# Router logits from the output projection and from the first layer norm's transposed x

## The chip, the core and the metric

The kernel runs on one core of a Trainium2 chip. The metric is device time in microseconds for one call, as the median of several runs. Engine names: PE is TensorE, PEld its weight loads, DVE is VectorE, ACT is ScalarE, POOL is GpSimd, SP is SyncE, which issues most DMAs.

## What is computed

A block with cross attention and a mixture of experts, for 2 x 1024 tokens of width 256, 16 heads of width 16, a context of 154 rows for each batch element, and 8 experts:

```python
x = x + attention(layernorm(x), ctx, mask) @ Wproj + bproj   # softmax with one extra zero logit
n = layernorm(x)                                  # 2048 rows
logits = n @ router_w.T                           # 8 experts
probs = softmax(logits); e = argmax(probs); p = max(probs)
pos = rank of the row among the rows of expert e  # capacity 384
h = gelu(n[rows of e] @ w1[e] + b1[e])            # 256 -> 1024
x = x + p * (h @ w2[e] + b2[e])                   # scattered back to the rows
```

## The kernel before

**Stages.** The tokens are four chunks c of 512, each of four tiles t of 128. `STAGES` lists the order that every engine follows for its own part: a start (layer norm, keys, first projections), then `scan` of chunk 0 (the maxima of the scores, TensorE into VectorE), then four mixes, a tail, and the experts. Mix c computes the scores of chunk c (20 units, `scores`), their exponentials on ScalarE (`exponentials`, L1160), the products with the values (`values`), the scan of chunk c+1, and for chunk c-1 the second half's division, the projection (`fold`) and the routing. `schedule()` writes this order out by hand: the mixes are divided into 21 slots each, counted through, and the tables `SCANS_AT` to `SLOT_AT` give each step its slot. Within a slot the rank orders the steps. Each engine works through the same list and does its part of each step; it never goes ahead of a step that waits.

**The maxima.** After a scan VectorE joins the maxima (L1373), PE transposes them (L857), ScalarE writes them, negated, and SP sends them by DMA into the queries' tile `qs` (L509). The first score of a chunk waits for that DMA.

**The routing.** For each tile `fold` multiplies the attention with `wp_sb` on PE (L932), VectorE adds the result to `xr` (which holds x and the bias already, L1405) and takes statistics of it (L1407, L1409); POOL makes the reciprocal deviation (`std_x1`, L693, L695). Then `route_steps` gives `xn2` (VectorE normalises the tile, L1417), `nT` (PE transposes it, L915; ScalarE copies it, L1166), `logits` (PE multiplies it with the router, L922; VectorE copies eight columns, L1425) and, once for a chunk, `pick` in three parts: maximum and difference (L1432, L1434), the chosen expert (L1441 to L1452), the sum of the exponentials and its reciprocal (L1455, L1457). ScalarE takes the exponentials between (`likely`, L1170). `place` and `slot` turn the choice into row numbers; `store_rows` sends the rows to DRAM once the reciprocal is there (L512 to L516).

**The tail.** After the last values of chunk 3 `tail_steps` does divide, fold and routing tile by tile; then `fill` makes the row numbers, POOL gathers the experts' rows (L737), and the first expert starts.

**Small banks.** The transposes, projections and logits share two PSUM banks (`small_bank`), used in turn in the order of `small_jobs()`; job n waits until the reader of job n-2 is done (`open_small`).

## Time and profile before

| what | us |
|---|---|
| median of 3 runs | 345.23 |
| the three runs | 343.53, 345.23, 345.63 |
| the profiled execution | 341.62 |
| its span, first to last instruction | 339.9 |
| PE busy in it | 289.9 |
| DVE busy | 231.3 |
| ACT busy | 174.6 |
| POOL busy | 148.2 |

Instructions of one engine overlap, so the sum of their durations is more than their busy time, and a matmul's cost is better read as the distance from its start to the next start. An idle engine costs nothing unless something waits for it. In the rows below a line in order of time gives start, duration, engine, line, operation, output and inputs with shapes, and in brackets the idle time before it with what ended it. x4 at the end of such a line says that it stands for four instructions in a row.

### The profile page before, as it was taken

Reading aid. Unit: us, or ns where it says so; the run is one execution under the profiler, and the core shown is the slowest. Engines: PE = TensorE matmul, PEld = TensorE weight load, DVE = VectorE, ACT = ScalarE, POOL = GpSimd, SP = SyncE. Lnnn points to the kernel's source line nnn. Section 1 sums busy time; section 2 is a strip of 40 time slices with the busy share of each in tenths; the row PEclk is TensorE's granted clock in tenths of the full one; section 3 lists DMA queues with packets and bytes.
Section 4 is the critical chain, followed back from the end, with each engine's and each line's share of the span. In section 5 each row is a group of like instructions: output and inputs, shape, how many; then the busy total and the mean of one; then the engine's idle time right before and its main releaser. Section 6 shows DMA issues by size and latency. Waiting matters only on the chain.

```text
span 339.9 us, 5559 instructions
## 1 busy us (share of the span) xinstructions
PE 289.9 (85%) x1836; PEld 205.1 (60%) x1836; DVE 231.3 (68%) x600; ACT 174.6 (51%) x307; POOL 148.2 (44%) x184
## 2 busy tenths in 40 slices
PE   2889799999999999996997730899999999999770
PEld 1446344444547355543463520799999999999770
DVE  6869878677987487759678663768474765556550
ACT  6364244444245442542465122498795987685650
POOL 7899704400140001000100308538989888745642
PEclk9999999999999999999999655599999999999996
DMA  8927789012480483003005535545554866611000
GB/s 229 278 54 214 181 196 287 0 30 62 160 161 2 143 223 72 1 2 129 2 0 174 198 126 177 143 171 172 173 155 174 268 219 171 195 27 37 5 18 12
DMA packets 32981, 42.84 MB, mean 126 GB/s; under 512 B 6275, under 2 KB 24215, under 8 KB 32945
## 3 DMA queue, kind: packets, MB, share of 16 engines
q1 hardware_dynamic: 30641, 37.24, 37.4%
q0 software_dynamic: 2304, 5.14, 5.2%
q8 instruction: 20, 0.33, 0.4%
q14 instruction: 16, 0.13, 0.1%
HBM read 31.22 MB, written 12.22 MB: 128 GB/s over the span
## 4 chain that ended last, share of the span: by engine, by line
PE 77%; DVE 12%; DMA 3%; issue 3%; ACT 2%; POOL 1%; SPq 0%; DVEq 0%; POOLq 0%; ACTq 0%
PE bank L1042 17%; PE bank L1055 14%; PE bank L880 5%; PE bank L904 5%; PE bank L907 4%; PE bank L932 4%; PE bank L843 4%; PE bank L844 4%; PE bank L883 4%; PE bank L788 3%; PE bank L922 2%; DMA xg<-rows,tok_load 2%; PE bank L887 2%; DVE ot L1386 2%; PE bank L1032 2%
## 5 line engine op out<-in xcount | busy, mean ns | idle before, releaser
L1160 ACT ACTIVATE pt<-bank 128x512 f32<-128x512 f32 x80 | 47.2, 598 | 64.6 <-PE bank L883 53.5
L693 POOL TENSOR_SCALAR var<-xr 128x1 f32<-128x1 f32 (+1 forms) x7 | 1.9, 264 | 115.2 <-DVE xr L1409 115.2
L1363 DVE TENSOR_REDUCE mx<-bank 128x4 f32<-128x512 f32 x64 | 41.6, 683 | 9.4 <-PE bank L844 8.7
L1261 ACT ACTIVATE h<-bank,b1T 128x256 f32<-128x256 f32 (+1 forms) x64 | 34.5, 539 | 23.7 <-PE bank L1042 23.6
L730 POOL TENSOR_TENSOR w_lo<-w_sb,w_hi 128x512 fp32r<-128x512 f32 x28 | 35.2, 1291 | 20.5 <-ACT w_hi L1268 20.4
L1055 PE MATMUL bank<-w_hi,h_hi 128*128 128x256 f32 x136 | 39.8, 293 | 0.0
L1055 PE MATMUL bank<-w_lo,h_hi 128*128 128x256 f32 x136 | 38.3, 282 | 0.0
L1055 PE MATMUL bank<-w_hi,h_lo 128*128 128x256 f32 x136 | 38.3, 281 | 0.0
L1620 DVE TENSOR_TENSOR h_lo<-h,h_hi 128x256 fp32r<-128x256 f32 (+1 forms) x64 | 29.7, 472 | 10.8 <-ACT h_hi L1262 9.6
L883 PE MATMUL bank<-qs,ks_main 128*128 128x512 f32 x64 | 36.8, 582 | 0.0
L737 POOL DMA_INDIRECT xg<-rows,tok_load x24 | 29.3, 1222 | 16.5 <-DVE tok_load L1525 9.5
L844 PE MATMUL bank<-kd_hi,q_hi 128*128 128x512 f32 x64 | 35.0, 583 | 0.0
L1262 ACT ACTIVATE h_hi<-bank,b1T 128x256 fp32r<-128x256 f32 (+1 forms) x64 | 34.5, 540 | 0.0
L880 PE MATMUL bank<-maskT,identb 128*128 128x512 bf16 x80 | 30.7, 384 | 3.6 <-issue 2.1
L750 POOL DMA_INDIRECT out_dram<-xg,tok_store x24 | 28.0, 1167 | 10.4 <-issue 6.2
L1042 PE MATMUL bank<-gT_hi,w_hi 128*128 128x256 f32 (+1 forms) x128 | 29.5, 313 | 3.5 <-DVE xg L1612 2.2
L1042 PE MATMUL bank<-gT_lo,w_hi 128*128 128x256 f32 (+1 forms) x128 | 29.2, 311 | 0.0
L1042 PE MATMUL bank<-gT_hi,w_lo 128*128 128x256 f32 (+1 forms) x128 | 29.1, 309 | 0.0
L1612 DVE SCALAR_TENSOR_TENSOR xg<-bank,xg 128x256 f32<-128x256 f32 x24 | 11.1, 482 | 24.4 <-PE bank L1055 24.3
L1055 PEld LDWEIGHTS bank<-w_hi,h_hi 128*128 128x128 f32 x136 | 25.8, 190 | 0.1
L1055 PEld LDWEIGHTS bank<-w_hi,h_lo 128*128 128x128 f32 x136 | 25.7, 189 | 0.0
L1055 PEld LDWEIGHTS bank<-w_lo,h_hi 128*128 128x128 f32 x136 | 25.7, 189 | 0.0
(181 smaller groups left out, 653.3 us busy)
## 6 DMA issues: line engine op xcount, KB each, us to landing
w_sb<-in_L_ffn_w_dram SPq DMA_DIRECT2D x16, 1024.0 KB, 5.8
qs<-q_dram SPq DMA_DIRECT2D x12, 512.0 KB, 7.1
rows<-xr SPq DMA_DIRECT2D x4, 520.0 KB, 3.3
xr<-in_x_dram SPq DMA_DIRECT2D x4, 512.0 KB, 5.2
q_dram<-q_hi SPq DMA_DIRECT2D x4, 512.0 KB, 2.8
q_dram<-q_lo SPq DMA_DIRECT2D x4, 512.0 KB, 3.7
out_dram<-xr SPq DMA_DIRECT2D x4, 512.0 KB, 4.2
ks_main<-k_dram SPq DMA_DIRECT2D x12, 64.0 KB, 2.1
```

The source lines that it names most:

```text
L730: p.tensor_tensor(w2_lo[e % 2][:, fs, :], w2_sb[e % 2][:, fs, :], w2_hi[e % 2][:, fs, :].bitcast(F32), ALU.subtract).then_inc(w2lo_made, 1)
L737: p.indirect_dma_start(xg[:, j, :], None, rows, bass.IndirectOffsetOnAxis(ap=tok_load[:, j:j + 1], axis=0), bounds_check=NTOK - 1, oob_is_ ...
L844: ins = mm(ps[:, :], q_hi[c % 2][:, half, tok_], kd_hi[:, half, 4 * h4:4 * h4 + 4, 0:P], start=False, stop=True)
L880: mm(ps[:, :], identb[:, :], maskT[c % 2][:, 0 if a is not None else 1, :], start=True, stop=False)
L883: ins = mm(ps[:, :], ks_main[b][:, g, a, :], qs[c % 2][:, g, :], start=False, stop=True)
L1042: ins = mm(ps[:, 0:width], w_[s][:, k, chunk], g_[:, s, k, 0:width], start=(n == 0), stop=(n == 3 * KC - 1))
L1055: ins = mm(ps[:, 0:D], h_[:, f, tile_], w_[s][:, f, :], start=False, stop=(f == FC - 1 and n == 2))
L1160: a.activation(pt[:, n % UN, :], st_bank[n % 2][:, :], ACT.Exp, scale=SCALE).then_inc(exp_done, 1)
L1261: a.activation(h32[:, f % HB, 0:width], h_bank[f % 4][:, 0:width], ACT.Gelu, bias=b_)
L1262: a.activation(h_hi[:, f, 0:width], h_bank[f % 4][:, 0:width], ACT.Gelu, bias=b_).then_inc(h_made, 1)
L1363: v.tensor_reduce(mx[:, t, 4 * u:4 * u + 4], scan_bank(c, n)[:, :].rearrange("p (h m) -> p h m", h=4), AX_X, ALU.max).then_inc(scan_read, 1)
L1620: v.tensor_tensor(h_lo[:, f, 0:width], h32[:, f % HB, 0:width], h_hi[:, f, 0:width].bitcast(F32), ALU.subtract).then_inc(hlo_made, 1)
```

## The change

The mean of the router's rows is subtracted from them once (`center`). With that the logits of a tile are (x1 times the centred router) times the tile's reciprocal deviation, and x1 is x + bias + attention @ Wproj. The three parts of x1 are multiplied with the router separately:

- Wproj times the router becomes eight more columns of `wp_sb` (`turn_w` transposes Wproj and the bias, `fuse` multiplies; bias times router goes to `cb`). `fold` then makes 264 columns instead of 256, and the last eight are the attention's part.
- x times the router comes from the first layer norm's transposed tile `xT`: `side` multiplies the router (filled up to 32 rows with zeros) with `xT`, four tiles into four groups of 32 partitions; `side_turn` transposes the result, and VectorE multiplies it with the first deviation `std1`, which POOL makes. `side_bias` on POOL adds `cb`.
- VectorE adds both in `fold`. `xn2`, `nT` and `logits` are gone. The reciprocal deviation is multiplied in `pick` after the difference to the maximum (`scaled`), and the exponentials are taken of that.

The slot tables are changed with it. The core of the diff:

```diff
-VALUES_AT = ([4, 8, 10, 15, 18, 20],
-            [7, 7, 10, 14, 20, 21],
-            [5, 10, 10, 19, 19, 20],
-            [3, 9, 10, 16, 19, 19])
+VALUES_AT = ([4, 8, 10, 14, 18, 20],
+            [7, 7, 10, 15, 20, 21],
+            [5, 10, 10, 19, 20, 20],
+            [4, 8, 12, 15, 21, 21])
...
-ROUTE_AT = (32, 31, 31)
+ROUTE_AT = (33, 29, 33)
-MAX_AT = (18, 20, 19)
+MAX_AT = (18, 19, 19)
+TURN_W_AT = (0, 0)
+FUSE_AT = 1
+SIDE_AT = (4, 14, 22)
+SIDE_TURN_AT = (5, 15, 23)
...
-            for i in range(5 + TT):
-                for step, _, j in route_steps(c, i):
-                    at(t0 + ROUTE_AT[c] + i, 4, step, c, j)
+            for i in range(3):
+                at(t0 + ROUTE_AT[c] + i, 4, "pick", c, i)
...
-    between = {4: ("small", 0, 0), 7: ("mask", 0, 0), 10: ("turn", 1, 0), 14: ("mask", 1, 0)}
+    between = {1: [("center", 0, 0)], 4: [("small", 0, 0)], 6: [("side", 0, 0)], 7: [("mask", 0, 0)], 9: [("side_turn", 0, 0)],
+               10: [("turn", 1, 0)], 14: [("mask", 1, 0)]}
...
             steps += [("divide", c, (1, n, i)) for n in range(3)]
-        if 1 <= i < 1 + TT:
+        if i:
             steps += [("fold", c, i - 1), ("std", c, i - 1)]
-        steps += route_steps(c, i - 2)
-    return steps + [("place", c, 0), ("slot", c, 0)]
+    return steps + [("pick", c, i) for i in range(3)] + [("place", c, 0), ("slot", c, 0)]
...
+                pool.wait_ge(std_made, c + 1)
+                p.tensor_tensor(std1[:, c * TT:(c + 1) * TT], var[:, :], rstd[:, :], ALU.mult).then_inc(dev_made, 1)
...
+            def side_bias(c):
+
+                pool.wait_ge(small_act, act_count(("fuse", 0)))
+                pool.wait_ge(small_dve, dve_count(("side_turn", c)))
+                sl = slice(c * TT, (c + 1) * TT)
+                p.tensor_tensor(sides[:, sl, :], sides[:, sl, :], cb[:, :].unsqueeze(1).to_broadcast([P, TT, E]), ALU.add).then_inc(side_made, 1)
...
+            def turn_w(n):
+
+                if n == 0:
+                    pe.wait_ge(l_small, 64)
+                ps = open_small(("turn_w", n))
                 for k in range(KC):
-                    ins = tr(ps[:, k * P:(k + 1) * P], xn2[:, t % 2, k * P:(k + 1) * P], ident[:, :])
+                    for a in range(KC if n == 0 else 1):
+                        from_ = wp_sb[:, a, k * P:(k + 1) * P] if n == 0 else bp_sb[:, k * P:(k + 1) * P]
+                        c0 = (KC * k + a) * P
+                        ins = tr(ps[:, c0:c0 + P], from_, ident[:, :])
                 ins.then_inc(small_full, 1)
 
-            def logits(c, t):
-                pe.wait_ge(small_act, act_count(("nT", c, t)))
-                ps = open_small(("logits", c, t))
+            def fuse():
+
+                pe.wait_ge(small_act, act_count(("turn_w", 1)))
+                ps = open_small(("fuse", 0))
+                for a in range(KC + 1):
+                    for k in range(KC):
+                        ins = mm(ps[:, a * E:(a + 1) * E], wpT[:, k, a, :], rT[:, k, 0:E], start=(k == 0), stop=(k == KC - 1))
+                ins.then_inc(small_full, 1)
+
+            def side_(c):
+
+                pe.wait_ge(small_act, act_count(("rT",)))
+                pe.wait_ge(small_act, act_count(("xT", c, KC - 1)))
+                ps = open_small(("side", c))
                 for k in range(KC):
-                    ins = mm(ps[:, 0:E], xn2T[:, t, k, :], rT[:, k, :], start=(k == 0), stop=(k == KC - 1))
+                    for t in range(TT):
+                        ins = mm(ps[RP * t:RP * (t + 1), 0:P], rT[:, k, :], xT[:, k, t * P:(t + 1) * P], start=(k == 0), stop=(k == KC - 1),
+                                 skip_group_check=True)
                 ins.then_inc(small_full, 1)
+
+            def side_turn(c):
+                pe.wait_ge(small_act, act_count(("side", c)))
+                ps = open_small(("side_turn", c))
+                tr(ps[:, 0:P], side[:, :], ident[:, :]).then_inc(small_full, 1)
 
...
-                    ins = mm(ps[:, 0:D], att[:, k, t * P:(t + 1) * P], wp_sb[:, k, :], start=(k == 0), stop=(k == KC - 1))
+                    ins = mm(ps[:, 0:D + E], att[:, k, t * P:(t + 1) * P], wp_sb[:, k, :], start=(k == 0), stop=(k == KC - 1))
...
+                pe.wait_ge(centered, 1)
...
+            def turned_w(n):
+                ps = full(("turn_w", n))
+                if n == 0:
+                    a.activation(wpT[:, :, 0:KC, :], ps[:, :].rearrange("p (k a n) -> p k a n", k=KC, a=KC), ACT.Copy).then_inc(small_act, 1)
+                else:
+                    a.activation(wpT[:, :, KC, :], ps[:, :].rearrange("p (k a n) -> p k a n", k=KC, a=KC)[:, :, 0, :], ACT.Copy).then_inc(small_act, 1)
+
+            def fused():
+                ps = full(("fuse", 0))
+                a.activation(wp_sb[:, :, D:D + E], ps[:, 0:KC * E].rearrange("p (a e) -> p a e", e=E), ACT.Copy)
+                a.activation(cb[:, :], ps[:, KC * E:(KC + 1) * E], ACT.Copy).then_inc(small_act, 1)
+
+            def sided(c):
+                ps = full(("side", c))
                 if c:
-                    act.wait_ge(small_full, job_at[("logits", c - 1, t)] + 1)
-                a.activation(xn2T[:, t, :, :].rearrange("p k n -> p (k n)"), ps[:, 0:D], ACT.Copy).then_inc(small_act, 1)
+                    act.wait_ge(small_full, job_at[("side_turn", c - 1)] + 1)
+                a.activation(side[:, :], ps[:, 0:P], ACT.Copy).then_inc(small_act, 1)
 
             def likely(c):
-                act.wait_ge(below_made, c + 1)
-                a.activation(lex[:, :, :], below[:, :, :], ACT.Exp).then_inc(lex_made, 1)
+                act.wait_ge(scaled_made, c + 1)
+                a.activation(lex[:, :, :], scaled[:, :, :], ACT.Exp).then_inc(lex_made, 1)
 
...
                 if t == 0:
                     dve.wait_ge(xb_made, c + 1)
+                    dve.wait_ge(side_made, c + 1)
+                    if c:
+                        dve.wait_ge(gate_made, c)
+                        dve.wait_ge(onehot_made, c)
                 ps = full(("fold", c, t))
                 tt = c * TT + t
+                v.tensor_tensor(lg[:, t, :], ps[:, D:D + E], sides[:, tt, :], ALU.add)
                 v.tensor_tensor(xr[:, tt, 0:D], ps[:, 0:D], xr[:, tt, 0:D], ALU.add).then_inc(small_dve, 1)
                 dve.wait_ge(small_dve, dve_count(("fold", c, t)))
                 steps.up(v.bn_stats(stats1[:, t, :], xr[:, tt, 0:D]))
                 steps.settle()
                 v.bn_aggr(xr[:, tt, D:D + 2], stats1[:, t, :]).then_inc(x1_made, 1)
...
+            def center():
+                dve.wait_ge(l_small, 64)
+                steps.up(v.bn_stats(r_stats[:, :], r_sb[:, :]))
+                steps.settle()
+                steps.up(v.bn_aggr(r_mv[:, :], r_stats[:, :]))
+                steps.settle()
+                v.tensor_scalar(r_sb[:, :], r_sb[:, :], r_mv[:, 0:1], None, ALU.subtract).then_inc(centered, 1)
+
+            def side_turn(c):
+                ps = full(("side_turn", c))
+                dve.wait_ge(dev_made, c + 1)
+                sl = slice(c * TT, (c + 1) * TT)
+                v.tensor_tensor(sides[:, sl, :], ps[:, 0:P].rearrange("p (t j) -> p t j", j=RP)[:, :, 0:E],
+                                std1[:, sl].unsqueeze(2).to_broadcast([P, TT, E]), ALU.mult).then_inc(small_dve, 1)
 
...
+                    dve.wait_ge(rstd_made, (c + 1) * TT)
+                    v.tensor_tensor(scaled[:, :, :], below[:, :, :], xr[:, sl, D + 1].unsqueeze(2).to_broadcast([P, TT, E]),
+                                    ALU.mult).then_inc(scaled_made, 1)
...
```

## Rows read from the trace of the kernel before

**Rows 1.** Busy time by stretch: from:to, length, engines' busy us, PEclk, DMA share, GB/s.
```profile
...
40.50:152.90 112.40, 110.11 (x616) 55.54 (x616) 82.57 (x195) 48.41 (x91) 15.01 (x23) 1.00 0.40 107
152.90:181.90 29.00, 25.68 (x182) 13.44 (x183) 22.27 (x90) 12.93 (x25) 1.28 (x2) 1.00 0.12 39
181.90:189.90 8.00, 4.09 (x22) 2.39 (x21) 7.42 (x28) 4.10 (x3) 1.70 (x4) 0.99 0.95 326
189.90:215.50 25.60, 9.63 (x50) 7.42 (x50) 13.46 (x54) 5.76 (x9) 11.27 (x12) 0.50 0.42 133
215.50:339.90 124.40, 111.74 (x851) 110.38 (x851) 72.44 (x155) 84.98 (x155) 83.04 (x69) 0.95 0.42 130
...
```

**Rows 2.** Order of time, VectorE, in the tail.
```profile
...
183.28 0.47 DVE L1386 STREAM_TRANSPOSE ot<-bank 128x128 f32<-128x128 f32 x2
...
184.65 0.42 DVE L1405 TENSOR_TENSOR xr<-bank,xr 128x256 f32<-128x256 f32 x1
...
185.67 0.48 DVE L1386 STREAM_TRANSPOSE ot<-bank 128x128 f32<-128x128 f32 x2
...
192.23 0.42 DVE L1405 TENSOR_TENSOR xr<-bank,xr 128x256 f32<-128x256 f32 x1 [1.24 <-PE bank L932]
...
197.57 0.19 DVE L1432 TENSOR_REDUCE lmax<-lg 128x4 f32<-128x32 f32 x1
...
198.58 0.18 DVE L1455 TENSOR_REDUCE lsum<-lex 128x4 f32<-128x32 f32 x1
...
199.05 0.19 DVE L1495 TENSOR_TENSOR cum<-bank,onehot 128x32 f32<-128x32 f32 x1
199.16 0.18 DVE L1497 TENSOR_TENSOR ebs<-ebase,onehot 128x32 f32<-128x32 f32 x1
...
```

**Rows 3.** Order of time, PE, in the tail.
```profile
...
184.72 1.13 PE L932 MATMUL bank<-wp_sb,att 128*128 128x256 f32 x4 [0.17 <-DVE att L1398]
...
190.15 2.05 PE L932 MATMUL bank<-wp_sb,att 128*128 128x256 f32 x4 [1.29 <-DVE xr L1405]
...
195.49 1.85 PE L922 MATMUL bank<-rT,xn2T 128*128 128x8 f32 x8
...
```

**Rows 4.** Order of time, POOL: the reciprocal deviation of the last tile.
```profile
...
193.81 0.57 POOL L695 TENSOR_TENSOR xr<-var,neghalf 128x1 f32<-128x1 f32 x1
...
```

**Rows 5.** Order of time, PE, in mix 2: routing steps and what follows them.
```profile
...
100.45 0.38 PE L915 MATMUL bank<-ident,xn 128*128 128x128 f32 x2
100.67 0.38 PE L880 MATMUL bank<-maskT,identb 128*128 128x512 bf16 x1
...
102.43 0.51 PE L922 MATMUL bank<-rT,xn2T 128*128 128x8 f32 x4
102.80 0.38 PE L880 MATMUL bank<-maskT,identb 128*128 128x512 bf16 x1
...
```

**Rows 6.** Instructions by line and form: count, busy us, mean ns, idle before.
```profile
...
L1407 DVE BATCH_NORM_STATS2 stats<-xr 128x6 f32<-128x256 f32 x16 | 6.8, 428 | 0.5
...
L1417 DVE TENSOR_SCALAR xn<-xr 128x256 f32<-128x256 f32 x16 | 6.5, 414 | 2.0 <-POOL xr L695 1.6 <-PE bank L915 0.4
...
```

**Rows 7.** Order of time, PE: values in 32-column groups; full-width projections.
```profile
...
61.99 1.07 PE L904 MATMUL bank<-pt,v_main 128*32 128x512 f32 x8
62.99 0.39 PE L880 MATMUL bank<-maskT,identb 128*128 128x512 bf16 x1
...
73.28 3.59 PE L788 MATMUL bank<-xT,wq_sb 128*128 128x512 f32 x8
...
```

**Rows 8.** Order of time, PE: the first score of mix 3.
```profile
...
154.66 0.38 PE L880 MATMUL bank<-maskT,identb 128*128 128x512 bf16 x1 [1.81 <-issue]
...
```

**Rows 9.** Order of time, VectorE and PE: the first scan and the first score.
```profile
...
22.64 2.48 DVE L1363 TENSOR_REDUCE mx<-bank 128x4 f32<-128x512 f32 x4
...
34.91 0.23 DVE L1373 TENSOR_TENSOR mxx<-mx,mxr 128x64 f32<-128x64 f32 x1
...
40.53 0.38 PE L880 MATMUL bank<-maskT,identb 128*128 128x512 bf16 x1 [1.30 <-DMA qs<-nmT]
...
```

More of the change, by code:

```diff
@@ L207, in step_jobs @@
     for step, c, t in steps:
-        if step in ("fold", "logits", "place"):
+        if step in ("fold", "place"):
             jobs.append(((step, c, t), "dve"))
@@ L704, in run @@
                         std_x1(c, i)
+                    if step == "fuse" or (step == "side_turn" and c):
+                        side_bias(c)
             make_consts()
@@ L1430, in pick @@
                 if i == 0:
[L1431 removed]
+                    dve.wait_ge(small_dve, dve_count(("fold", c, TT - 1)))
                     steps.up(v.tensor_reduce(lmax[:, :], lg[:, :, :], AX_X, ALU.max))
@@ L1472, in run @@
                         fold(c, i)
-                    if step == "xn2":
-                        row(c, i)
-                    if step == "logits":
-                        logits(c, i)
+                    if step == "center":
+                        center()
+                    if step == "side_turn":
+                        side_turn(c)
                     if step == "pick":
```

128 lines of the change are left out of this document (63 added, 65 removed).

## The prediction

> **What bounds the kernel now.** I read four views, in this order. First the busy time by stretch, to cut the span into stages and see which engine fills each. From 40.5 to 152.9 us, while scores and scan share TensorE, PE is busy 110.1 of 112.4 us; from 152.9 to 181.9, the last chunk with no scan beside it, 25.7 of 29.0; from 181.9 to 215.5, the tail and the gather, only 13.7 of 33.6, mostly at half clock; after 215.5 the experts fill PE again [rows 1]. So a us of PE work taken from the second or third stage is worth about a us, and in the tail the order of single instructions counts. Second, VectorE and PE in order of time in the tail: this is the chain that the change cuts. Third, the start, where VectorE reads the first scan without a pause. Fourth, PE's neighbours of the removed instructions, which give their price as start-to-start distances (a matmul's own duration overlaps the next one's).
>
> **The tail, step by step.** Before, VectorE runs four divides and the first folds in turn: a divide takes 184.65 - 183.28 = 1.37 us, a fold 185.67 - 184.65 = 1.02 [rows 2]. The last fold's addition starts at 192.23, because PE's last projection starts at 190.15 and takes 2.05 us, where the one at 184.72 took 1.13 [rows 2, 3]. The clock explains this: it is 2.4 GHz until the last tenths before 189.9 (mean 0.99 over 8 us) and 1.2 GHz from there to 215.5 [rows 1]. Then come xn2, its transposes, the copies and the logits: the last two logits end at 195.49 + 1.85 = 197.34, and pick starts at 197.57 [rows 2, 3].
>
> After, none of that lies between the last fold and pick. Each fold gains one small VectorE addition of eight columns; of two small operations that don't wait for each other the second starts 199.16 - 199.05 = 0.11 us after the first [rows 2], so I take 0.10. xn2 rows no longer stand between folds and divides, and the last projection needs the bank of the second fold instead of the third's. So att of the last tile is made at 183.28 + 3 x 1.37 + 2 x (1.02 + 0.10) = 189.63, where the first summand is the start of the second divide. PE projects it at the half clock as before, 2.05 us: 191.68 (at the full clock 1.13: 190.76). VectorE's fold: 1.12, so pick starts at 192.80 instead of 197.57.
>
> From there the new chain is longer. Before, VectorE's lsum starts 198.58 - 197.57 = 1.01 after pick and the place chain's first product at 199.05, 1.48 after [rows 2]. After, `scaled` stands ahead of the exponential and waits for the reciprocal deviation from POOL. Before, that one ends at 193.81 + 0.57 = 194.38, 2.15 after the fold's addition at 192.23 [rows 2, 4]; so after at 191.68 + 0.10 + 2.15 = 193.93, slightly after pick's 1.01 (193.81). Then `scaled` 0.2, ScalarE's exponential and two handovers 0.35 (estimates from the small operations here, some 0.2 each), and 0.47 for lsum and reciprocal as before: the place chain starts at 194.95 instead of 199.05. Queued behind the wait for the exponential are place, slot and the row store, so it counts in full. **Gain of the tail: 4.1 us**; with the clock still full for the last projection 5.0; with 0.6 more of handovers 3.5. What follows (place, slot, row store, gather, first expert) keeps its order and its distances from that point, so it moves as a block. The row store leaves on the same signal, with the same distance to the gather. Chunk 2's row store leaves earlier, which takes its bytes out of the way of the expert weights.
>
> **The mixes (40.5 to 181.9).** Removed for each of 12 tiles: two transposes, 100.67 - 100.45 = 0.22 us, and a logits product, 102.80 - 102.43 = 0.37 [rows 5]. That is 0.59 x 4 = 2.36 us of PE in each of mixes 1, 2 and 3. VectorE's four xn2 rows (0.41 each, [rows 6]) and ScalarE's copies go too; both engines have slack here, so I price these at nothing, and what hides it is PE's full occupation; in the tail, where that cover is gone, they are part of the chain counted above.
>
> Added on PE: six transposes of weights and bias, at 0.22 / 2 = 0.11 each [rows 5], 0.65; the fused product, 6 matmuls, each in 2 records of 0.37 / 4 = 0.09 [rows 5], 1.1; for each chunk one transpose of the narrow product, 0.11; each projection eight columns wider, 1.13 x 8/256 = 0.03. The narrow product itself shows nowhere before: 8 matmuls, 16 records of 128 columns into four 32-column groups. In series it is 16 x 0.11 = 1.74 us, with the 0.11 of a transpose's record of 128 columns [rows 5]. The values have the same 32-column form: their 8 records of 512 columns take 1.07 us where 8 full-width records of 512 columns take 3.59 [rows 7], 3.4 times as long; by that ratio the narrow product is 0.5. I take 0.7, near the values row with something for records a quarter as long; 0.5 and 1.74 are the ends.
> The Trainium skill (TensorEngine Tiling (Array Packing), Key Properties) says that tiles run matmuls in parallel, and that changing the tiling mode drains TensorE, which speaks against many short visits to the mode, as this change makes. The rows show the parallel tiles and no drain: the score behind the values starts at 62.99, 1.00 us after their first record and inside their span [rows 7]. By the rule, with a drain as long as the whole pass the narrow product would cost 1.0 instead of 0.5; the sum above does without it.
>
> By mix: 0 gains 0.65 + 1.1 + 2 x 0.81 = +3.4; 1 has -2.36 + 0.12 = -2.25; 2 has chunk 3's narrow product, -2.36 + 0.81 + 0.12 = -1.4; 3 has -2.25. Sum -2.5. The new slot tables also put one values batch behind the last maxima's transposes in mix 2. Today PE stands 1.81 us there for the transfer of the maxima [rows 8]; a batch of 1.0 us [rows 7] covers half: -0.8. Against it: ScalarE's exponential of the route now waits for the end of pick's second step instead of its first, with the scores' exponentials queued behind; the step takes 1.0 us [rows 2], and PE has other work in mixes 1 and 2 but little in 3: +0.4, between 0 and 1 per mix. **Mixes: -2.9**, with ends at -3.9 (narrow product at 0.5, no hold) and +1.6 (in series, held, no gain at the maxima).
>
> **The start.** From 22.64 to 34.91 VectorE reads the first scan back to back, and the maxima made then go by DMA to the first score at 40.53, which waits for them [rows 9]. The change puts three operations on the router's eight rows into this chain: statistics 0.43, an aggregate and two handovers 0.2 (estimate: a fold's 1.02 holds an addition, such statistics and an aggregate), subtraction 0.41 [rows 2, 6], together 1.0; the loads they need were issued at the start and nobody was seen waiting for them. The narrow product's reading adds 0.2, and PE's second transposed x now needs a bank that VectorE frees only there, perhaps 0.15 net. No idle time of VectorE hides it. **Start: +1.35**, between 0.9 and 2.0. POOL's extra small products go unpriced: POOL stands for most of the mixes [rows 1], and the sums that wait on VectorE there have the next chunk's deviation queued behind them, two slots later.
>
> **Sum:** +1.35 - 2.9 - 4.1 = -5.65 us. The profiled execution took 341.62 us with a span of 339.9; it becomes 336.0. The median of the runs, 345.23, is 3.6 above the profiled one; I keep that distance: **339.6**. The experts' 124.4 us [rows 1] are unchanged in this sum.
>
> **Rivals.** *Same: the tail's gain is spent early.* Narrow products in series (+3.1 over three), held exponentials and the longer start leave the mixes at up to +1.6; with +2.0 at the start and -3.5 to -4.1 in the tail the net is 0.1 to -3.4: 341.8 to 345.3, say 343.5. For it speaks that mix 0 has no idle PE; against it that the values run side by side. *Slower: the clock falls in mix 3.* Losing 2.25 us of PE work there, in a stage that is already 89% busy, it could let PE go to 1.2 GHz before the tail. The mix itself saw no fall before, the tail did [rows 1]. Each us of PE work done at half clock costs another us; from 5.65 us of it on the gain is gone, and 11 us of it give 350.6. Against it: mix 3 loses time along with the work and keeps its mixture of scores, values and projections. The Trainium skill (TensorE: Matmul & The Clock Gate, Part 1) has the clock fall where activity lapses, and the trace agrees with the two levels and with a fall in the tail. *More: better than forecast.* If the last projection still gets the full clock, the groups overlap fully and nothing is held, -3.9, -5.0 and +0.9 give -8.0: 337.2. *The tail's saving is not handed on:* the gather also needs the rows in DRAM; but the store is released by the same point of the chain, so I give this no chance of its own.
>
> **Numbers.** The forecast as reasoned (337.9 to 341.7) 0.56, better than that 0.18, the same-rival 0.20, slower by the clock or by a wait I did not see 0.06. The range takes the bounds of the terms without the last rival: 336.0 to 343.3. About 1% (3.5 us) is what a measurement of this kernel can tell from no change: faster by more than that 0.74, within it 0.20, slower 0.06.
>
> **What would show it.** Right: first score 1 to 2 us later (near 41.9); no instruction between the last fold and pick in the tail, pick some 9.5 us after the start of the second divide instead of 14.3; PE in mix 0 longer by 3 to 4, mixes 1 and 3 shorter by 2; narrow products of 0.5 to 0.9 us a chunk. Wrong: narrow products near 1.7 us, ScalarE waiting on `scaled` while PE idles, a granted clock under 1.00 before the tail, or a first score near 43.

## The result and the profile after

The changed kernel takes 332.27 us (median of 4: 331.37, 332.00, 332.54, 332.88) against 344.38 for the kernel before (median of 4, the three runs known before and one of 342.08): ratio 0.970, 95% interval 0.9661 to 0.9739. Faster, as forecast, but by 12.1 us where 5.65 were forecast, and below the range that ended at 336.0. The profiled execution took 332.0 us with a span of 330.1, against 341.62 and 339.9. Three executions of a second, slower state (348.4 and 348.9 us of the kernel before, 346.4 of e10) stay out of all ratios and ranges below.

The first view is the busy time by stretch of the changed kernel: the four mixes, the tail up to the place chain, from there to the first expert, and the experts (start and end, length, busy time of PE, PEld, DVE, ACT, POOL, granted clock, DMA share, GB/s). It answers to [rows 1].

```profile
41.96:82.89 40.93, 39.74 (x246) 20.31 (x246) 27.84 (x64) 18.44 (x40) 8.42 (x15) 1.00 0.44 126
82.89:121.47 38.58, 38.21 (x205) 18.43 (x204) 29.95 (x73) 15.82 (x28) 5.54 (x9) 1.00 0.45 125
121.47:152.59 31.12, 31.12 (x192) 15.17 (x191) 23.32 (x56) 13.14 (x23) 1.52 (x3) 1.00 0.28 66
152.59:177.15 24.56, 23.14 (x157) 10.50 (x157) 20.54 (x87) 11.41 (x21) 1.27 (x2) 1.00 0.19 63
...
177.15:189.08 11.93, 5.36 (x35) 3.26 (x34) 10.45 (x44) 4.27 (x4) 3.20 (x8) 0.93 0.71 228
189.08:205.59 16.51, 2.19 (x14) 1.30 (x14) 8.72 (x35) 4.05 (x5) 9.59 (x8) 0.50 0.53 174
205.59:330.10 124.51, 112.05 (x851) 110.70 (x851) 73.96 (x155) 84.95 (x155) 78.91 (x69) 0.95 0.42 130
```

The same view of the kernel before, cut at its own mixes:

```profile
40.56:78.72 38.16, 36.96 (x194) 16.77 (x194) 26.66 (x61) 16.67 (x33) 8.28 (x13) 1.00 0.49 135
78.72:119.60 40.88, 40.46 (x230) 21.27 (x228) 31.24 (x76) 17.56 (x32) 5.39 (x8) 1.00 0.41 111
119.60:152.85 33.25, 32.66 (x199) 17.45 (x198) 24.62 (x58) 14.18 (x26) 1.27 (x2) 1.00 0.29 69
152.85:181.87 29.02, 25.65 (x182) 13.41 (x182) 22.27 (x90) 12.93 (x25) 1.28 (x2) 1.00 0.12 39
```

A mix here lasts from the end of the last values before it (mix 0: from the first score) to the end of its own last values. Beside the sum of the prediction:

| stretch | forecast | measured |
|---|---|---|
| start, to the first score | +1.35 | 41.96 - 40.56 = +1.40 |
| mixes 0 to 3 | -2.9 | 135.19 - 141.31 = -6.12 |
| tail, last values to place chain | -4.1 | 11.93 - 17.18 = -5.25 |
| place chain to the end | 0 | 141.02 - 140.85 = +0.17 |
| sum | -5.65 | -9.80 |

So 3.2 of the 4.2 us that the spans were better than forecast lie in the mixes, and 1.15 in the tail. The rest of the miss lies between a profiled execution and the median: the forecast kept 3.6 us between the two, and the changed kernel has 0.27.

The tail, VectorE in order of time, answers to [rows 2]:

```profile
178.57 0.47 DVE L1450 STREAM_TRANSPOSE ot<-bank 128x128 f32<-128x128 f32 x2
...
186.18 0.41 DVE L1474 TENSOR_TENSOR xr<-bank,xr 128x256 f32<-128x256 f32 x1
...
187.19 0.15 DVE L1500 TENSOR_REDUCE lmax<-lg 128x4 f32<-128x32 f32 x1
...
188.77 0.19 DVE L1526 TENSOR_REDUCE lsum<-lex 128x4 f32<-128x32 f32 x1 [0.29 <-ACT lex L1230]
...
189.08 0.18 DVE L1566 TENSOR_TENSOR cum<-bank,onehot 128x32 f32<-128x32 f32 x1
```

Pick starts 187.19 - 178.57 = 8.62 us after the start of the second divide, where before it was 14.3 and the forecast said 9.5 at the half clock and 8.6 at the full. The place chain follows 1.89 us after pick (forecast 2.15); VectorE waits there 0.29 us for the exponential. PE of the same kernel, in order of time, shows the narrow product behind a values batch, and that the last projection had the full clock:

```profile
49.93 1.07 PE L923 MATMUL bank<-pt,v_main 128*32 128x512 f32 x8
50.81 0.62 PE L958 MATMUL bank<-xT,rT 128*32 128x128 f32 x16
51.36 0.39 PE L899 MATMUL bank<-maskT,identb 128*128 128x512 bf16 x1
...
184.90 1.16 PE L974 MATMUL bank<-wp_sb,att 128*128 128x264 f32 x4 [1.21 <-DVE att L1462]
```

The last projection takes 1.16 us, not the 2.05 of [rows 3]. The narrow product's 16 records hold PE for 51.36 - 50.81 = 0.55 us, against 0.7 taken and 0.5 and 1.74 as ends: the groups run side by side.

The Trainium skill (TensorEngine Tiling (Array Packing), Key Properties) has a change of tiling mode drain TensorE. The prediction read no drain in [rows 7], but the distances show a small price, which agrees with the rule. A values batch holds PE for 62.99 - 61.99 = 1.00 us where a full-width product follows [rows 7], and for 50.81 - 49.93 = 0.88 where the narrow product of the same 32-column form does: leaving the form costs 0.12 us. A scan product holds PE for 0.50 to 0.51 us ahead of 32-column groups (122.82 to 123.33 ahead of a narrow product) and for 0.43 ahead of a full-width one (48.95 to 49.38): entering it costs some 0.08. Two of the three narrow products in the mixes stand behind a values batch and take over its way out, so they add 0.55 - 0.12 = 0.43 us; the third, between full-width products, adds 0.57 (123.33 to 123.90) and 0.08 on the way in, 0.65. The prediction's case for the rule, a drain as long as the whole pass, did not come.

### The profile page after: what moved, and what is told of

The parts are those of the page before. It is cut to its first block, busy times and chain, and to the rows that moved or that the text cites. A ratio compares the mean times of both kernels' runs of the same rounds, so it can differ in the third digit from the quotient of the medians.

```text
span 330.1 us, 5497 instructions
## 1 busy us (share of the span) xinstructions
PE 282.0 (85%) x1826; PEld 196.4 (59%) x1826; DVE 229.3 (69%) x595; ACT 170.6 (52%) x299; POOL 144.5 (44%) x193
## 4 chain that ended last, share of the span: by engine, by line
PE 78%; DVE 11%; issue 3%; DMA 3%; ACT 2%; POOL 1%; SPq 0%; DVEq 0%; POOLq 0%
PE bank L1089 17%; PE bank L1102 15%; PE bank L899 5%; PE bank L923 5%; PE bank L926 4%; PE bank L974 4%; PE bank L862 4%; PE bank L863 4%; PE bank L902 4%; PE bank L807 3%; DMA xg<-rows,tok_load 2%; PE bank L906 2%; PE bank L1079 2%; DVE mx L1427 2%; PE bank L797 1%
## 5 line engine op out<-in xcount | busy, mean ns | idle before, releaser
L1208 ACT ACTIVATE pt<-bank 128x512 f32<-128x512 f32 x80 | 46.4, 597 | 51.2 <-PE bank L902 39.0
L1691 DVE TENSOR_TENSOR h_lo<-h,h_hi 128x256 fp32r<-128x256 f32 (+1 forms) x64 | 30.4, 476 | 12.8 <-ACT h_hi L1326 11.7
L769 POOL DMA_INDIRECT out_dram<-xg,tok_store x24 | 24.3, 1013 | 10.5 <-issue 6.3
L1102 PEld LDWEIGHTS bank<-w_hi,h_hi 128*128 128x128 f32 x136 | 25.9, 190 | 0.1
L862 PE MATMUL bank<-negm,identb 128*128 128x512 bf16 x64 | 24.9, 390 | 1.1 <-ACT q_hi L1166 0.7
```

Source lines behind the costliest of these rows:

```text
L862: mm(ps[:, :], identb[:, :], m_, start=True, stop=False)
L1102: ins = mm(ps[:, 0:D], h_[:, f, tile_], w_[s][:, f, :], start=False, stop=(f == FC - 1 and n == 2))
L1208: a.activation(pt[:, n % UN, :], st_bank[n % 2][:, :], ACT.Exp, scale=SCALE).then_inc(exp_done, 1)
L1691: v.tensor_tensor(h_lo[:, f, 0:width], h32[:, f % HB, 0:width], h_hi[:, f, 0:width].bitcast(F32), ALU.subtract).then_inc(hlo_made, 1)
```

## Experiments

The stages of each profiled execution, cut as above ("to gather" is from the place chain to the first expert's transposes):

| kernel | first score | mix 0 | mix 1 | mix 2 | mix 3 | tail | to gather |
|---|---|---|---|---|---|---|---|
| before | 40.56 | 38.16 | 40.88 | 33.25 | 29.02 | 17.18 | 13.20 |
| after | 41.96 | 40.93 | 38.58 | 31.12 | 24.56 | 11.93 | 13.27 |
| e1, before again | 40.92 | 38.13 | 40.89 | 33.24 | 30.60 | 16.16 | 13.25 |
| e2, new tables alone | 41.78 | 39.68 | 43.16 | 34.80 | 33.86 | 15.78 | 13.20 |
| e3, new code, old tables | 42.61 | 41.23 | 39.76 | 31.94 | 27.14 | 11.92 | 13.31 |
| e4, `center` ahead of the scan | 40.82 | 40.92 | 38.58 | 31.12 | 24.58 | 12.89 | 13.37 |
| e5, filler on PE | 41.66 | 40.93 | 38.58 | 31.12 | 24.58 | 11.93 | 13.61 |
| e6, before, short tail | 40.84 | 38.15 | 40.90 | 33.24 | 29.03 | 11.21 | 13.23 |
| e7, old slots in mix 3 | 41.67 | 40.93 | 38.58 | 31.12 | 28.51 | 11.93 | 13.18 |
| e8, one entry undone | 42.55 | 40.93 | 38.58 | 31.11 | 25.17 | 12.89 | 13.19 |
| e9, maxima first | 40.84 | 40.93 | 38.58 | 31.24 | 24.59 | 11.92 | 13.18 |
| e10, before, one entry | 40.65 | 38.16 | 40.89 | 33.34 | 29.02 | 17.19 | 13.24 |
| e11, old values in mix 3 | 43.13 | 40.93 | 38.57 | 31.12 | 26.22 | 11.93 | 13.10 |
| e12, old folds in mix 3 | 41.70 | 40.94 | 38.58 | 31.12 | 30.21 | 11.92 | 13.09 |

A mix repeats to about 0.1 us where its part of the order is the same, except where the clock falls in it. The first score repeats less well: it comes at 40.56 to 41.78 in the five rows of the table with the start of before (mean 40.95) and at 41.66 to 43.13 in the seven with the start of after (mean 42.18). The experiments come from three sets of runs with runs of the kernel before in each; across sets the stages are compared, and the times by their ratios.

### The kernel before once more (e1)

No edit.

> The kernel before, unchanged, to see what its executions differ in: the profiled one took 341.62 us, the others 342.1 to 345.6, while the changed kernel's lie within 331.4 to 332.9. Theory: the difference is a clock that falls earlier or comes back later around the tail, so that an execution near 345 us has a mean granted clock below 0.945 and the extra us lie between the last values and the first expert's first 8 us. Rival: the extra us are spread over the mixes (a slot order with little slack), with the clock the same: then the stage from the first score to the last values takes 143 to 145 us instead of 141.4.

343.37 us, median of 10, ratio 1.0013 (0.997 to 1.0055). Its profiled execution differs from that of the kernel before in two stages by a us or more: mix 3 is 1.58 us longer and the tail 1.02 us shorter (the first score comes 0.36 later). PE in order of time and the granted clock in mix 3:

```profile
155.00 0.38 PE L880 MATMUL bank<-maskT,identb 128*128 128x512 bf16 x1 [1.82 <-issue]
...
156.62 2.08 PE L932 MATMUL bank<-wp_sb,att 128*128 128x256 f32 x4 [0.45 <-DVE att L1398]
```

```profile
155.00:157.00 2.00, 1.55 (x9) 0.88 (x10) 1.76 (x7) 1.16 (x2) 0.00 (x0) 0.88 1.02 344
157.00:159.00 2.00, 2.00 (x6) 1.37 (x6) 1.83 (x13) 0.00 (x0) 0.00 (x0) 0.50 0.24 79
159.00:161.00 2.00, 2.00 (x8) 1.34 (x6) 1.78 (x8) 0.60 (x1) 0.00 (x0) 0.77 0.00 0
```

PE waits 1.82 and 0.45 us, as in the profiled execution of before (1.81 and 0.45), but here the clock falls to 1.2 GHz behind them and a projection takes 2.08 us. In this execution the tail then has the full clock. The same waits gave a fall in one execution and none in another. The theory looked for the fall around the tail and found it elsewhere; the rival had the mixes right, but not its unchanged clock.

### The tables alone, and the code alone (e2, e3)

e2 gives the old code the new slots of all steps that it has, except folds, routing, place and slot:

```diff
-SCANS_AT, VALUES_AT, DIVIDE_AT, LAST_DIVIDE_AT, STATS_AT, NORM_AT, TURN_AT, PROJ_AT, MASK_AT, MAX_AT of before
+the same tables of after
```

> The kernel before with the changed kernel's slot tables for scan, values, division, statistics, norm, turn, projection, mask and maxima; fold, route, place and slot keep theirs, since the old routing steps end later. Theory A: the tables are worth 1.5 to 2.5 us of PE's waits, mainly in mix 3 (3.3 us of idle PE before, 1.4 after): 342 to 343 against a median of 344.4, mix 3 some 27.5 us instead of 29.0. Theory B: the waits went because the routing steps went, and the tables alone give nothing: 344 to 345, mix 3 at 28.5 to 29.5.

350.35 us, ratio 1.0203 (1.012 to 1.0286): slower, which no theory had. Half of it lies in mix 3. PE's larger waits there, in order of time:

```profile
162.87 1.13 PE L920 MATMUL bank<-wp_sb,att 128*128 128x256 f32 x4 [1.31 <-DVE att L1386]
...
188.51 0.36 PE L990 MATMUL bank<-negm 128*128 128x24 bf16 x8 [1.80 <-DVEq L1508]
```

The first projection waits longer for the divide (1.31 us for 0.45), and the slot products stand 1.80 us for the place chain of the old routing, which before were not waited for in mix 3; the values stand behind them, and the clock is 0.77 from 187 to 191 us and 0.66 from there to the mix's end. From 188.81 to that end the values take 4.47 us, where before they took 2.79: 1.7 of the 4.84 us that mix 3 lost are the fall's. So the new slots are not better slots by themselves. But e2 is a mixture of new and old slots, and e12 below shows the same two waits with the short routing (1.42 and 1.72 us), where folds and place stand as before: new values and divides need the new folds and place. In e2 the old routing has the second part of pick, which place needs, at slot 80, where the short one has it at 76. New folds, or an earlier routing, on the old code were not run, nor was it taken apart what each table costs the old code in mixes 0 to 2.

e3 is the converse: the changed code with the old slots for every step that both have.

```diff
-the tables of after, SCANS_AT to SLOT_AT
+the tables of before (TURN_W_AT, FUSE_AT, SIDE_AT, SIDE_TURN_AT stay)
```

> The changed kernel with the old slot tables for all steps that both kernels have. Theory A: 1.5 to 2.5 us slower than the changed kernel (334 to 335), PE's wait for the maxima ahead of mix 3 back at about 1.8 us. Theory B: within 0.7 us of the changed kernel's 332.3.

337.12 us, ratio 0.9836 (0.9759 to 0.9914): 4.85 us over the changed kernel, twice what theory A gave the tables. By mix, in us (the tables alone are those that e2 changes):

| mix | forecast, work alone | code alone (e3 - before) | tables on top (after - e3) | tables alone (e2 - before) |
|---|---|---|---|---|
| 0 | +3.4 | +3.07 | -0.30 | +1.52 |
| 1 | -2.25 | -1.12 | -1.18 | +2.28 |
| 2 | -1.4 | -1.31 | -0.82 | +1.55 |
| 3 | -2.25 | -1.88 | -2.58 | +4.84 |
| sum | -2.5 | -1.24 | -4.88 | +10.19 |

The busy time of e3 by mix:

```profile
42.61:83.84 41.23, 40.04 (x246) 20.12 (x246) 28.00 (x64) 18.63 (x40) 8.42 (x15) 1.00 0.44 126
83.84:123.60 39.76, 38.47 (x205) 18.37 (x204) 29.81 (x73) 15.88 (x28) 5.53 (x9) 1.00 0.42 115
123.60:155.54 31.94, 31.29 (x192) 15.12 (x191) 23.34 (x56) 13.02 (x23) 1.52 (x3) 1.00 0.30 71
155.54:182.68 27.14, 23.66 (x157) 10.58 (x158) 20.49 (x87) 11.81 (x21) 1.27 (x2) 1.00 0.24 80
```

PE's busy time in the four mixes goes from 135.73 us before to 133.46 with the code alone, -2.27 where the forecast of the work was -2.5, so the prices of the instructions were right. What PE stands idle goes from 5.58 to 6.61: with the old order a good part of the removed work turns into waiting. With the new tables it is 2.98, and the busy time another 1.25 less. In e3's mix 3 one sees both:

```profile
157.34 0.38 PE L887 MATMUL bank<-maskT,identb 128*128 128x512 bf16 x1 [1.81 <-issue]
...
158.97 1.16 PE L962 MATMUL bank<-wp_sb,att 128*128 128x264 f32 x4 [0.45 <-DVE att L1450]
...
162.59 1.06 PE L911 MATMUL bank<-pt,v_main 128*32 128x512 f32 x8 [0.69 <-ACT pt L1196]
...
173.49 0.39 PE L887 MATMUL bank<-maskT,identb 128*128 128x512 bf16 x1
...
174.33 0.39 PE L887 MATMUL bank<-maskT,identb 128*128 128x512 bf16 x1 [0.22 <-ACT pt L1196]
...
174.94 0.39 PE L887 MATMUL bank<-maskT,identb 128*128 128x512 bf16 x1
...
175.65 0.39 PE L887 MATMUL bank<-maskT,identb 128*128 128x512 bf16 x1
```

Three waits of 2.95 us in all, and from 173.49 scores alone, with nothing between them (before, the transposes and logits lay there): they start 0.6 to 0.85 us apart, at the pace of ScalarE's exponentials of some 0.6, where PE started the one at 173.49 0.46 us after the one before it. Their overlapping records still look busy. The same three steps in the changed kernel, the first score, the first projection and the first values batch of mix 3:

```profile
153.55 0.38 PE L899 MATMUL bank<-maskT,identb 128*128 128x512 bf16 x1 [0.96 <-issue]
...
156.03 1.16 PE L974 MATMUL bank<-wp_sb,att 128*128 128x264 f32 x4
...
158.46 1.07 PE L923 MATMUL bank<-pt,v_main 128*32 128x512 f32 x8
```

One wait of 0.96 us is left of the three: the projection stands behind four scores instead of two, and the values batch behind five instead of four.

### Mix 3 alone (e7, e11, e12)

e7 is the changed kernel with the slots of before for what runs in mix 3, except place and slot of chunks 0 and 1, which run there too and stay as changed (slots 65 to 76 instead of 63 to 73); e11 takes only the first two lines of its edit, e12 only the others.

```diff
 VALUES_AT[3]       -[4, 8, 12, 15, 21, 21]  +[3, 9, 10, 16, 19, 19]
 DIVIDE_AT[3]       -[13, 13, 18]            +[11, 13, 13]
 LAST_DIVIDE_AT[2]  -[20, 20, 20]            +[20, 21, 21]
 FOLD_AT[2]         -[24, 25, 27, 31]        +[22, 23, 25, 29]
 ROUTE_AT[2], PLACE_AT[2], SLOT_AT[2]  -33, 76, 84  +31, 80, 82
```

> The changed kernel with the slots of before for the steps that run in mix 3 alone: the values and divides of chunk 3, the last divide, folds, pick, place and slot of chunk 2. All else as changed. Theory (the tables are worth what they are because each mix's own order fills PE's standing time): mixes 0 to 2 as in the changed kernel (40.96, 38.58, 31.12 us), mix 3 about 27.1 us as in the kernel with all old slots (where it was 27.14, against 24.56), so 334.9 us, 2.6 over the changed kernel's 332.3. Rival (mix 3 is long with old slots because the mixes before it hand it over late): mix 3 within 0.8 us of 24.56, so 332.3 to 333.1 us. Tail 11.9, or 12.9 where the last projection falls to half clock.

335.28 us, ratio 0.9726 (0.9661 to 0.9791), an interval that still overlaps with the changed kernel's, so the stages decide. Mixes 0 to 2 are those of after and mix 3 is 28.51, 3.95 longer, so each mix's own order counts. It is longer than e3's 27.14 since the clock falls. PE in order of time, then the granted clock:

```profile
153.28 0.58 PE L902 MATMUL bank<-qs,ks_main 128*128 128x512 f32 x1 [0.97 <-issue]
...
155.74 2.12 PE L974 MATMUL bank<-wp_sb,att 128*128 128x264 f32 x4 [1.41 <-DVE att L1462]
```

```profile
157.00:159.00 2.00, 2.00 (x6) 1.32 (x6) 0.93 (x4) 0.24 (x1) 0.00 (x0) 0.50 0.00 0
```

Here the wait for the maxima is the short one of the changed kernel (0.97 for 1.81), but the first projection now waits 1.41 us instead of 0.45: 2.38 against 2.26 together. From 155.74 to 159.70 PE then does the two projections and the score that took 161.30 - 158.97 = 2.33 us in e3: the fall costs 1.63, and without it e7 would lose 2.3, e3's 2.58 nearly.

> The changed kernel with the slots of before for the values and divides of chunk 3 alone (the folds, pick, place and slot of chunk 2 in mix 3 as changed). Theory (the loss lies in the first projection's wait for VectorE's divide and in the exponentials' pace, each with its own entries): only the second of them comes back, mix 3 at 25.1 to 25.9 us. Rival: values and divides carry all that mix 3's tables were worth, 27.1 us.

Mix 3 is 26.22 us, 334.44 in a single execution: a little more than the 25.1 to 25.9 expected, and not 27.1. A new wait shows, PE for pick's choice:

```profile
171.91 0.19 PE L1035 MATMUL bank<-onehot,trib 128*128 128x32 bf16 x1 [1.15 <-DVE onehot L1514]
```

> The changed kernel with the slots of before for the last divide, folds, pick, place and slot of chunk 2 in mix 3 alone (values and divides of chunk 3 as changed). Theory: the first projection stands one slot into the mix again and waits some 1.4 us for VectorE's divide, as in the kernel with all of mix 3's old slots; mix 3 at 26.0 to 26.5 us, up to 1.9 more if the clock falls there. Rival: the folds' slots are worth nothing by themselves, mix 3 within 0.4 us of 24.6.

Mix 3 is 30.21 us, 336.88 in a single execution, far over both expectations. The first projection waits 1.42 us as expected, and at the end PE stands 1.72 us for the place chain and loses the clock:

```profile
177.78 0.36 PE L1049 MATMUL bank<-negm 128*128 128x24 bf16 x8 [1.72 <-DVEq L1591]
178.07 1.82 PE L923 MATMUL bank<-pt,v_main 128*32 128x512 f32 x8
```

From 178.07 to their end the values there take 4.48 us, where the changed kernel's take 2.78 (174.37 to 177.15), so 1.7 us are the clock's. At the first projection the clock stayed at 1.00 behind the same waits as in e7 (0.97 and 1.42 us). Without the falls one half of the old slots costs 1.7 us, the other 3.9, both together 2.3: the entries don't add up. Values, divides, folds and place have to suit each other. (e11 and e12 are one execution each.)

### The entry that the prediction counted (e8, e10)

e8 undoes it in the changed kernel, e10 makes it alone in the kernel before:

```diff
 e8   VALUES_AT[2]  -[5, 10, 10, 19, 20, 20]  +[5, 10, 10, 19, 19, 20]
 e10  VALUES_AT[2]  -[5, 10, 10, 19, 19, 20]  +[5, 10, 10, 19, 20, 20]
```

> The changed kernel with one entry of the tables undone: the fifth values batch of mix 2 one slot earlier, ahead of the last maxima's transposes, as before. The prediction gave this entry 0.8 us, and it was all that it gave the tables. Theory of the prediction: PE stands 1.8 us instead of 0.96 for the transfer of the maxima at the start of mix 3, the rest is unchanged, so 333.1 us against 332.3. Rival: the clock falls when PE stands the longer time, as it did in one execution of the kernel before, and mix 3 grows by 2.4 us: 334.7 us. Second rival: the batch only changes its place, under 0.3 us.

334.01 us, ratio 0.9705 (0.9643 to 0.9767), beside 0.970 for the changed kernel: no difference that the ratios tell. In the profile PE's wait is 1.84 us again and mix 3 is 25.17, 0.61 longer, near the 0.8. (The tail is longer by 0.96, for a last projection at half clock.)

> The kernel before with one entry of the tables taken from the change: the fifth values batch of mix 2 one slot later, behind the last maxima's transposes. The prediction gave this entry 0.8 us wherever it stands. Theory of the prediction: PE's wait of 1.81 us ahead of mix 3 halves, mix 3 goes from 29.0 to 28.2 us, 0.8 us under the kernel before. Rival (an entry is worth something only with those around it): the first projection of mix 3 waits for VectorE's divide, which this entry doesn't move, so the wait there grows from 0.45 to about 1.3 us and mix 3 stays at 29.0; no change of the time, apart from executions in which the clock falls in mix 3.

342.55 us, ratio 0.9997 (0.9957 to 1.0037): nothing, as the rival said. PE in order of time:

```profile
153.99 0.38 PE L880 MATMUL bank<-maskT,identb 128*128 128x512 bf16 x1 [0.95 <-issue]
...
156.47 1.13 PE L932 MATMUL bank<-wp_sb,att 128*128 128x256 f32 x4 [1.31 <-DVE att L1398]
```

The wait for the maxima falls from 1.81 to 0.95, just as predicted, and the next one grows from 0.45 to 1.31, by exactly what was gained; mix 3 stays at 29.02. VectorE's divide starts from the last values of mix 2, which the entry doesn't move. So the entry is worth 0.6 us where the folds stand later, and nothing where they stand as before.

### The maxima still earlier (e9)

The changed kernel with `center` first, as in e4 below, and a second values batch behind the maxima's transposes:

```diff
-[5, 10, 10, 19, 20, 20]
+[5, 10, 10, 20, 20, 20]
```

> The changed kernel with two edits: the three operations on the router's rows stand ahead of VectorE's first scan readings (as in the earlier run, which gave 331.5), and a second values batch of mix 2 stands behind the last maxima's transposes. The maxima are made at 148.48 in the changed kernel and their transposes start at 149.28, behind a values batch of 1.06. Theory: the transposes start 0.6 to 0.8 us earlier, PE's wait of 0.96 us ahead of mix 3 falls to 0.2 to 0.4 and mix 3 to about 23.9 us: 330.8 us or, without a fall of the clock in the tail, 329.9. Rival: the work behind (VectorE's divide, ScalarE's exponentials) takes over, mix 3 stays at 24.5: 331.5 us.

331.86 us, ratio 0.9689 (0.9648 to 0.973). PE in order of time at the start of mix 3:

```profile
152.98 0.39 PE L899 MATMUL bank<-maskT,identb 128*128 128x512 bf16 x1 [0.23 <-ACT pt L1208]
...
155.03 1.16 PE L974 MATMUL bank<-wp_sb,att 128*128 128x264 f32 x4 [0.86 <-DVE att L1462]
```

The wait for the maxima is gone, and PE waits 0.86 us for the divide: mix 3 stays at 24.59, as the rival said. What starts mix 3 is the chain from the last values over VectorE's divide to the first projection. The first score and with it the span gain what e4 gained.

### The start (e4)

```diff
+                    if c == 0:
+                        center()
```
ahead of VectorE's part of the first projection instead of `center` behind the first scan readings.

> The changed kernel with the centring of the router moved ahead of the first projection's low part on VectorE, where VectorE waited for ScalarE before. Theory (start's term): VectorE's chain of maxima ends 1.0 us earlier (36.0 instead of 37.0), the first score comes 0.7 to 1.0 us earlier (about 41.0), the time is about 331.4. Rival: the transfer of the maxima, 2.24 us now where it was 3.19 in the kernel before, grows again when it starts earlier, so the first score gains at most 0.3 us and the time stays at 332.0 to 332.3.

331.51 us, ratio 0.9671 (0.958 to 0.9761). The first score comes 1.14 us earlier than in the profiled execution of after (1.36 earlier than the mean of the seven), a little more than the theory's 0.7 to 1.0, and all four mixes keep their lengths, so a us of the start is a us at the end of the mixes; the ratio is too wide to show it in the time. In the profiled execution 0.96 of it is lost again in the tail: the clock falls in its second projection, VectorE's divides hide what the third loses, and the last, at half clock, counts.

```profile
183.76 2.13 PE L974 MATMUL bank<-wp_sb,att 128*128 128x264 f32 x4 [0.24 <-DVE att L1462]
```

### The tail alone (e6)

The kernel before without `xn2`, `nT` and `logits` of chunk 3:

```diff
-    for i in range(7 + TT):
+    for i in range(1 + TT):
...
-        steps += route_steps(c, i - 2)
-    return steps + [("place", c, 0), ("slot", c, 0)]
+    return steps + [("pick", c, i) for i in range(3)] + [("place", c, 0), ("slot", c, 0)]
```

> The kernel before with the second layer norm's rows, their transposes and the logits of the last chunk left out; its routing takes the logits of chunk 2 instead, so the output for that chunk is another (this part of the computation is left out), and the experts may be loaded differently. Theory: the tail from the last values to the place chain shrinks from 16.2 to 17.2 us to 11.3 to 12.5 (below the changed kernel's 11.9 to 12.9 by the 0.6 us that the scaling ahead of the exponential adds there), and place chain to first expert stays 13.2: the tail's gain is that of the removed chain alone. Rival: the tail's gain comes from the earlier clock and slots of the changed kernel's mix 3, and the tail stays above 14 us here.

The tail is 11.21 us, 0.1 below the expectation and with the last projection at the full clock, the way to the gather 13.23. (The experts, loaded otherwise, take 133.0 us, and its 341.7 us say nothing.) VectorE in order of time:

```profile
191.90 0.15 DVE L1431 TENSOR_REDUCE lmax<-lg 128x4 f32<-128x32 f32 x1
...
193.37 0.18 DVE L1495 TENSOR_TENSOR cum<-bank,onehot 128x32 f32<-128x32 f32 x1
```

The place chain starts 1.47 us after pick, as in [rows 2], where the changed kernel takes 1.89: the scaling and the later exponential cost 0.4 us of the 0.7 between 11.93 and 11.21; the other 0.3 lies ahead of pick. The removed chain is the tail's gain; the slots of mix 3, which here are those of before, have no part in it.

### The half clock behind the tail (e5)

28 products in fp32 on PE in the changed kernel, while it would stand for the gather:

```diff
+            for _ in range(28):
+                mm(st_bank[0][:, 0:P], ident[:, :], ident[:, :], start=True, stop=True)
```

> The changed kernel with 28 matmuls of 128x128 in fp32 on data at hand and into a bank that nobody reads, issued on PE in the tail, behind the slot products and ahead of the wait for the gathered tokens. The output is unchanged. Theory: PE comes to the first expert at 2.4 GHz instead of 1.2; the first expert's 48 products took 8.47 us where the same products of a later expert took 5.69, so the experts stage of 127.7 us gets 2 to 3 us shorter: 329.5 to 330.3 us. Rival: the clock is 1.2 GHz for these 28 matmuls too and comes back no earlier: no change, 332.3 us; or they last longer than the gather and the first expert starts up to 3 us later: 335 us.

331.67 us, ratio 0.964 (0.9574 to 0.9706): no difference from the changed kernel. PE in order of time, and the granted clock:

```profile
192.30 8.43 PE L1135 MATMUL bank<-ident 128*128 128x128 f32 x56
202.41 1.44 PE L1079 MATMUL bank<-ident,gn 128*128 128x128 f32 x6 [1.68 <-DVE gn L1655]
```

```profile
198.00:200.00 2.00, 2.00 (x20) 2.00 (x19) 0.00 (x0) 0.00 (x0) 1.39 (x3) 1.00 1.01 410
...
206.00:208.00 2.00, 2.00 (x11) 2.00 (x11) 2.00 (x5) 0.84 (x2) 1.70 (x2) 0.50 0.36 100
```

The clock rises during the filler, but between filler and first expert PE waits 1.68 and 1.50 us more, and the expert starts at 1.2 GHz all the same: neither the theory's 2.4 GHz for the expert nor the rival's filler at 1.2 throughout.

## Why the prediction was wrong

**The step that failed is the price of the slot tables**, "-0.8", the one entry that it could read off a wait. They are worth 4.9 us with the new code (e3). The failure is of kind, not of size alone: the prediction took the removed PE work as gain and the order as given. The order is what decides how much of the removed work turns into time: without a new one only 1.24 of the 2.27 us came out (forecast 2.1, with the 0.4 for the exponential), so the tables' miss of 4.1 us shows in the mixes as 3.2. Where routing takes three slots instead of nine, place can stand at slot 76 instead of 80, values, divides and folds move with it, and of the waits of 1.81, 0.45 and 0.69 us in mix 3 only one of 0.96 is left. The one entry taken for itself is worth nothing in the kernel before (e10).

**The distance from the profiled execution to the median**, "I keep that distance", is the second error, 3.3 us, as much as the 3.2 by which the mixes came out better. It belonged to the pair of profile and runs, not to the kernel: the executions of before in the three sets of runs lie from 340.3 to 347.0 us, the four of the changed kernel from 331.4 to 332.9, and 341.62 was one of the short ones. In the set beside e1 the two shortest executions of before (340.3 and 340.4) had a mean granted clock of 0.954 and 0.955, the two longest (344.7 and 344.8) 0.941 and 0.940; but two of 344.5 and 344.6 had 0.929, so the mean clock alone doesn't order them. e1's profile shows one place where it is lost, mix 3; that all of the spread is the clock, and that the changed kernel is steadier for its shorter waits there, is argued, not shown: the four executions of e4, which differs in its start alone, lie from 330.1 to 333.5.

**The tail** was right in its mechanism and its sum; the forecast took the half clock for the last projection on both sides. At the half clock on both sides the tail gains 17.18 - 12.89 (e4) = 4.29 us, at the full clock 16.16 (e1) - 11.93 = 4.23, and 4.1 was forecast. The profiled pair had one of each, and that us can't be laid to the change: the last projection had the full clock in some executions and the half in others with the old tail (before and e1) and with the new (after and e4). The saving was handed on: from place chain to gather it is 13.1 to 13.6 us in all kernels.

**The start** came as forecast in its sum, +1.40 for +1.35 (+1.23 by the means of the table's rows), and in its main term: 24.14 to 25.20 in the changed kernel, 1.06 us, on the router's rows (forecast 1.0). The rest is partly luck: the narrow product's reading took 0.10 for 0.2, the wait for the second transposed x 0.60 for 0.15, VectorE's first reading began 0.30 later, and the way from the joined maxima to the first score became 0.71 shorter (37.02 to 41.93, before 34.91 to 40.53), which the forecast didn't have.

**The work on PE** came within 0.25 us over four mixes. Mix 0 was forecast at +3.4 and is +2.8 (+3.07 with the old tables): the weights' transposes 0.65 as taken, the fused product 1.25 for 1.1, the narrow product 0.55 for 0.7. The route's exponential, priced at 0.4 for what it holds up, cost nothing: ScalarE does stand 2.63 us for `scaled` in mix 1 and 1.16 in mix 2, but PE has other work there and waits for ScalarE in neither mix; in mix 3 PE's two waits for it, 0.23 us each, are not behind the route's exponential. The prediction's "no drain" was a misreading, of 0.2 us a visit at most.

**Rivals.** *Same* falls with the narrow product and the held exponentials, *slower* with the clock: it is 1.00 in mix 3 of the changed kernel. *Better* had all three of its conditions (full clock, groups side by side, nothing held) and still gave 337.2, because it too knew the tables by one entry and kept the distance of 3.6.

**Left open:** whether the old code, re-ordered for itself in full, would gain as well, since e2 moves only a part of its slots; and which entries carry the 1.2 and 0.8 us in mixes 1 and 2; no kernel took them apart. None of e4, e5 and e9 can be told from the changed kernel by its ratio, though their profiled spans are shorter than its 330.1 (329.4, 329.5 and 328.7).

## What to carry to other kernels

Where engines follow an order written by hand, removing work and re-ordering for it are one change: price the new order by the waits that each neighbour hands to the next, not entry by entry, and follow a removed wait to what is late behind it before counting it as gain. Take the distance between a profile and a median from many executions of one kernel, and give it its own width in the range. Compare stages at the same clock: a us between two profiles may be the clock of one execution.

## What the runs showed of the hardware

The clock's fall is not a property of the order alone: with waits of 1.8 and 0.45 us ahead of the same products the clock stayed at 2.4 GHz in one execution and fell to 1.2 in another (e1), with 0.97 and 1.4 us ahead of the first projection it fell in e7 and stayed in e12, and the last projection of the tail took 1.16 us in after, e5 and e7 and 2.13 in e4 and e8, whose tails run the same order. The price was 1.0 us in the tail and 1.6 in mix 3. The Trainium skill (TensorE: Matmul & The Clock Gate, Part 1) says of the slow products at a kernel's start that their count varies from run to run of one kernel; no row here counts those, but the falls in mid-kernel vary in the same way. A visit to the 32-column form among full-width products cost some 0.2 us here, 0.08 on the way in and 0.12 on the way out, and a second batch of that form right behind the first paid neither again. And a filler that brings the clock up does not keep it: it ran 8.43 us and ended at 2.4 GHz, and behind waits of 1.68 and 1.50 us the expert began at 1.2.
